# The combine matmul of a mixture of experts, contracted over 128 rows in place of 64

**Profiler page.** The page is one execution under the profiler, slowest core; times in us unless marked ns, Lnnn a source line. Parts: engine busy times, 40 slices in busy tenths (PEclk is TensorE's granted clock), DMA queues, the critical chain, the costliest instruction groups (busy, mean ns, idle before and its releaser), DMA issues. The chain is left out here.

```text
span 1001.8 us, 16829 instructions
## 1 busy us (share of the span) xinstructions
PE 819.9 (82%) x5227; PEld 710.8 (71%) x5243; DVE 656.8 (66%) x1256; ACT 437.0 (44%) x1101; POOL 488.6 (49%) x399
## 2 busy tenths in 40 slices
PE   4315899999996169999999970599759799999996
PEld 3114788888885069999999970377557677777775
DVE  7985565665653459999999966678757633433333
ACT  4643555555561135655555541588625122212210
POOL 3744743433433556556556538545260744444442
PEclk9757999999996579999999995699859899999999
DMA  4014000000005447777777713000021111111101
GB/s 175 0 24 141 1 2 1 0 0 0 0 1 189 178 138 205 219 207 210 217 205 215 211 48 110 1 1 0 2 64 49 37 56 37 55 44 48 55 0 42
DMA packets 40454, 79.82 MB, mean 80 GB/s; under 512 B 5984, under 2 KB 20448, under 8 KB 40416
## 3 DMA queue, kind: packets, MB, share of 16 engines
q1 hardware_dynamic: 33968, 70.57, 23.6%
q10 hardware_dynamic: 4912, 4.59, 1.3%
q0 software_dynamic: 1536, 4.20, 1.3%
HBM read 68.33 MB, written 11.01 MB: 79 GB/s over the span
## 5 line engine op out<-in xcount | busy, mean ns | idle before, releaser
L84 POOL TENSOR_TENSOR c_w_lo<-c_w,c_w_hi 128x512 fp32r<-128x512 f32 x105 | 140.0, 1334 | 97.2 <-ACT c_w_hi L959 96.0
L84 POOL TENSOR_TENSOR e_h_lo<-e_hid,e_h_hi 128x512 fp32r<-128x512 f32 x48 | 64.8, 1349 | 137.1 <-DVE e_h_hi L1982 137.1
L91 PE MATMUL gu_ps<-xT_hi,c_w_hi 128*128 128x256 f32 x420 | 121.1, 288 | 1.4 <-DVE xT_lo L84 1.4
L92 PE MATMUL gu_ps<-xT_lo,c_w_hi 128*128 128x256 f32 x420 | 119.7, 285 | 0.0
L93 PE MATMUL gu_ps<-xT_hi,c_w_lo 128*128 128x256 f32 x420 | 119.7, 285 | 0.0
L1975 DVE TENSOR_TENSOR e_gated<-e_ring,e_silu 128x512 f32<-128x512 f32 x40 | 27.7, 691 | 115.3 <-PE e_ring L93 115.3
L84 DVE TENSOR_TENSOR c_w_lo<-c_w,c_w_hi 128x256 fp32r<-128x256 f32 x105 | 99.9, 952 | 3.2 <-ACT c_w_hi L959 3.2
L959 ACT ACTIVATE c_w_hi<-c_w 128x768 fp32r<-128x768 f32 x105 | 88.0, 840 | 9.1 <-ACT ys L968 9.1
L1759 ACT ACTIVATE e_silu<-e_ring 128x512 f32<-128x512 f32 x40 | 24.0, 599 | 154.9 <-PE e_ring L93 154.9
L690 POOL TENSOR_TENSOR probs_n<-probs,rinv 128x512 f32<-128x512 f32 x32 | 33.3, 1041 | 107.1 <-DVE rinv L758 107.1
L91 PEld LDWEIGHTS gu_ps<-xT_hi,c_w_hi 128*128 128x128 f32 x420 | 81.6, 194 | 1.8 <-DVE xT_lo L84 1.8
(11 more groups left out here) (311 smaller groups left out, 2466.0 us busy)
## 6 DMA issues: line engine op xcount, KB each, us to landing
c_w<-in_pack SPq DMA_DIRECT2D x105, 384.0 KB, 3.5
pack<-in_pack SPq DMA_DIRECT2D x24, 448.0 KB, 3.3
x_slots<-zeros SPq DMA_DIRECT2D x4, 960.0 KB, 7.8
xs<-x_slots SPq DMA_DIRECT2D x15, 256.0 KB, 3.4
y_slots<-ys ACTq DMA_DIRECT2D x15, 256.0 KB, 3.5
w_stage<-in_wo SPq DMA_DIRECT2D x4, 512.0 KB, 5.3
x<-in_x SPq DMA_DIRECT2D x2, 512.0 KB, 4.9
a_stage<-in_wq SPq DMA_DIRECT2D x2, 512.0 KB, 8.5
```

The source lines that it names most:

```text
L84: return eng.tensor_tensor(out, x, high.bitcast(fp32), ALU.subtract)
L91: pe.matmul(out, sh, mh, start=first, stop=False, skip_group_check=True)
L92: pe.matmul(out, sh, ml, start=False, stop=False, skip_group_check=True)
```

**Old kernel.**

| what | value |
|---|---|
| time, median of three | 1005.2 us |
| span of the profiled execution | 1001.8 us |
| TensorE matmul busy | 819.9 us (82%) |
| VectorE, ScalarE, GpSimd busy | 656.8, 437.0, 488.6 us |
| window 800 to 988 us (the loop over blocks): TensorE, VectorE, GpSimd busy | 188.00, 70.63, 80.61 us of 188.00; granted clock 1.00 |
| window 776 to 800 us (the first four blocks): TensorE busy | 17.97 us of 24.00; granted clock 0.82 |
| TensorE's waits from 660 us on: on VectorE for the normalised input | 8.4 us, one wait |
| the same: on GpSimd for the low part of the hidden tile | 7.3 us, four waits |
| combine matmul (48 in all) and its weight load, median | 498 and 183 ns |

**Task.**

```python
probs = softmax(x @ gate_weight.T)                  # 32 experts
topv, topi = top_k(probs, 8)                        # weights, thresholded at TAU, normalised
combine = zeros((T, 32)).at[arange(T)[:, None], topi].add(routing_weights)

def expert_step(acc, xs):                           # for each of 32 experts, 96 inner channels
    w_gu, w_d, c_e = xs
    g, u = split(x @ w_gu.T, 2)
    return acc + (silu(g) * u) @ w_d.T * c_e[:, None]
```

**Modification.**

`combine2` grows from 64 to 128 columns per token, of which the last 64 are set to zero once by VectorE; it is transposed into a `cT` of 128 rows, and the combine matmul contracts over all 128. The 0/1 table in the pack already has 128 rows (row r answers for expert r modulo 32).

```diff
-        combine2 = m.sb("combine2", [P, B, 2, E1], f32r)
-        cT = m.sb("cT", [2 * E1, T], f32r)
+        combine2 = m.sb("combine2", [P, B, P // E1, E1], f32r)
+        cT = m.sb("cT", [P, T], f32r)
...
-                    act.activation(cT[:, 512 * h:512 * (h + 1)], acc[h][0:2 * E1, :, :].rearrange("p r c -> p (r c)"), ACT.Copy)\
+                    act.activation(cT[:, 512 * h:512 * (h + 1)], acc[h][:, :, :].rearrange("p r c -> p (r c)"), ACT.Copy)\
...
-                    pe.wait_ge(c_split, 2)
+                    pe.wait_ge(c_split, 3)
...
-                            t = pe.transpose(acc[h][0:2 * E1, :, :].rearrange("p r c -> p (r c)")[:, P * b:P * (b + 1)],
+                            t = pe.transpose(acc[h][:, :, :].rearrange("p r c -> p (r c)")[:, P * b:P * (b + 1)],
...
-                    pe.matmul(bank(blk, par, h, 2)[:, :], w_hi[par][0:2 * E1, PACK:PACK + P], cT[:, 512 * h:512 * (h + 1)],
+                    pe.matmul(bank(blk, par, h, 2)[:, :], w_hi[par][:, PACK:PACK + P], cT[:, 512 * h:512 * (h + 1)],
...
             def _(dve):
+                dve.memset(combine2[:, :, 2:P // E1, :].bitcast(fp32), 0.0).then_inc(c_split, 1)
                 dve.wait_ge(rstd_step, 3)
```

**After the run.** The edit saved 1.7% of the run time.

The changed kernel took 987.06 us (median of four, 986.68 to 987.75), beside 1004.91 us for the kernel before in the same comparison: ratio 0.9829, 95% interval 0.9816 to 0.9841, which is 16.0 to 18.5 us less. The forecast was 989.2 us in a range of 986 to 993. The span of the profiled execution fell from 1001.8 to 985.4 us.

What follows compares the result with a forecast made beforehand. TensorE was taken to bound the kernel from 800 to 988 us; 40 halves times 0.39 us save 15.6 us, early halves under 1 us, added work costs about 1 us; net 16 us, so 989.2 us, range 986 to 993.

Steps and rivals of the forecast that it cites:

- TensorE sets the time in the loop: From 800 to 988 us TensorE is busy 188.00 of 188.00 us, so its savings per half block shorten the kernel.
- TensorE's only wait for GpSimd's low part: TensorE's one wait on GpSimd's low half of the hidden tile, said to lie before the 800 to 988 us window.
- the gaps come from the row count: Around the 64-row combine matmul, late starts were put down to the row count going from 128 to 64 and back.
- the 0.39 us that the forecast gave a pair: Surplus around one combine matmul: 0.09 us before it, 0.20 behind it, 0.10 at the first down matmul.
- the array empties at a change: Reading of the idle weight loads: the array empties when the row count goes from 128 to 64 and back.
- The loop's term: Saving around the combine matmuls: 40 halves times 0.39 us, 15.6 us off.
- The early halves: Eight halves limited by the hidden-tile chain, which may give under 1 us.
- The added work: One VectorE memset, about 0.7 us or less, and eight transposes with a wider result, about 0.3 us in all.
- The sum: Whole kernel: net 16 us saved, giving 989.2 us.
- The way to slower: Gaps come from the instruction stream around the combine matmul: nothing saved, 1 us added, 1006.2 us; chance of slower 0.02.

**Why the prediction was right.**

The main cause: the 64-row combine matmul stood among 128-row matmuls, so the row count changed twice in every half block, and each change cost about 0.2 us and kept the next weights from being loaded ahead. With 128 rows the half block of the loop takes 4.41 us in place of 4.79, and the kernel 987.06 us in place of 1004.91.

- **That TensorE sets the time in the loop** held. It was busy without a break from 800 to 988 us before, and from 800 to 970 us after; VectorE (69.04 of 170 us) and GpSimd (80.80) are still far from full, so the saving reached the end. The prediction put TensorE's only wait for GpSimd's low part before the loop; there is one more behind it, of 1.4 us at 993.6 us, which grew to 1.8 us. It took nothing away: from the last combine matmul to the end it is 11.7 us before and 11.5 us after.
- **That the gaps come from the row count** was read from the weight load: it stood idle 0.35 us before the 64-row matmul and began only with it. With the row count alone put back to 64 and the rest of the change kept, the kernel took 1003.0 us beside 1004.21 before: the gain is gone, and the 15.8 us of idle time before these loads are back.
- **That it is the change, and not the 64 rows**, is shown by two runs that issue the 64-row matmul twice in each of the loop's 40 halves. Directly one behind the other, they took 1012.38 us, 8.2 us more than before, about the streaming alone (40 x 0.23 = 9.2 us). With 128-row matmuls on both sides of each, they took 1028.75 us, 24.5 us more: streaming and two more changes (40 x 0.62 = 24.8 us). The two runs differ by 16.4 us; 40 pairs of changes at the 0.39 us that the forecast gave a pair make 15.6 us.
- **That the array empties at a change** fits the rows: at all 78 changes of row count from 804 us to the end of the loop of the kernel before, the load and the matmul of the new row count start 0.07 to 0.08 us before the end that the profile models for the matmul before them, while between equal row counts the next matmul ordinarily starts 0.15 to 0.17 us before it. So 0.08 to 0.09 us pass at a change, and 0.11 us more behind the first matmul, whose load starts no earlier than itself. The Trainium skill, page TensorEngine Tiling (Array Packing), section Key Properties, says that a change of tiling mode drains the engine; this case's trace goes with that, at about 0.2 us per change in all. How the array empties inside is not visible in a trace.
- **The loop's term**, 40 halves times 0.39 us or 15.6 us, measured 15.2 us over 39 distances of combine matmuls, about 0.39 us each.
- **The early halves** were said to be limited by the chain through the hidden tile and to give under 1 us. That held: counted from the first combine matmul, their last group of down matmuls starts 20.92 us later in place of 21.09, because TensorE still waits for GpSimd there (5.9 us before, 5.6 us after). The stretch up to the first combine matmul of the loop was shorter by 1.8 us all the same. Nearly all of the other 1.6 us goes with the clock, not with the rows: before, a stretch at the lower level (granted clock 0.51) fell on the first gates of the loop; after, it fell among the early halves. The run with the second 64-row matmul directly behind the first, and with the early halves left as they were, bears this out: there too the low stretch fell early, and the same instructions took 25.7 us (776.4 to 802.1 us) in place of 27.0. The forecast had no term for this, so that part of the outcome is luck.
- **The added work**, put at up to 1 us, cost next to nothing: the zeroing took 0.48 us and ended while VectorE had still 1.37 us to wait for GpSimd, and the eight transposes took 1.04 us and not 1.03.
- **The sum**: the forecast's net of 16 us is the loop's 15.6 us with the small terms taken to cancel. Between the two profiled executions 15.2 us came from the loop, 1.8 us from the stretch before it and 0.2 us from behind it, less the 0.8 us by which the first combine matmul came later: 16.4 us. The timed medians lie 17.85 us apart, with an interval of 16.0 to 18.5 us. Of the 2.1 us between 989.2 and 987.06 us, 0.3 us is the kernel before (1005.2 us in the forecast, 1004.91 in the comparison); for the rest the runs show no cause but where the low clock falls.
- **The way to slower**, gaps from the instruction stream around the matmul, fell: the same stream of waits is there after the change, and the gaps are not; with 64 rows put back in that stream, they return.

**What to carry to other kernels.**

Look for a single matmul with a small contraction among full-height ones: if the weight load before it, and the one behind it, begin only with their own matmuls after an idle time that no semaphore ends, the row setting probably changes there, at about 0.2 us per change here. Rows of zeros were the cheap way out: 512 moved columns cost 0.23 us with 64 rows and with 128. Or put the small matmuls next to each other, so that a change is paid once for several of them, as the run with two in a row shows (1012.38 us, beside 1028.75 with the two apart). It pays only where TensorE is the engine that sets the time, as in the loop here; the early halves, which wait for GpSimd, gave 0.2 us. Beside 128 rows only 64 and 96 were tried.

**What the runs showed of the hardware that was not expected.**

Not every smaller contraction costs this: with 96 rows the combine matmul follows 128-row matmuls at 0.23 us with its weights loaded ahead, as with 128, and the kernel took 989.63 us. If TensorE has row settings, 96 and 128 rows share one. And behind a change the next matmul of the same setting is late too, by 0.11 us, although its own weights are loaded in time. This part of the price is not special to a change: the kernel after has it behind a wait for GpSimd, where all row counts are 128 and the load also begins only with its matmul. The next matmul starts 0.22 us later there and not 0.12:

```profile
788.32 0.39 PE L91 MATMUL e_acc<-e_w_hi,e_h_hi 128*128 128x256 f32 x1 [0.44 <-POOL e_h_lo L84]
788.54 0.28 PE L92 MATMUL e_acc<-e_w_lo,e_h_hi 128*128 128x256 f32 x1
```
